# Three copies instead of two for the tile one-hots and their weights in a graph-network kernel

**Profiler page.** The page is one execution under the profiler, slowest core; times in us unless marked ns, Lnnn a source line. Parts: engine busy times, 40 slices in busy tenths (PEclk is TensorE's granted clock), DMA queues, the critical chain, the costliest instruction groups (busy, mean ns, idle before and its releaser), DMA issues.

```text
span 6280.4 us, 148642 instructions
## 1 busy us (share of the span) xinstructions
PE 5162.0 (82%) x47405; PEld 3866.4 (62%) x47405; DVE 4270.4 (68%) x14186; ACT 3084.0 (49%) x7697; POOL 4038.9 (64%) x4177
## 2 busy tenths in 40 slices
PE   3398899899898889998989898997888878888545
PEld 2266666666666666666666666666777777777522
DVE  7687878777888777777788777776454454444322
ACT  1155454544554545444455445454666666666312
POOL 4777777767676666667667666667555565555610
PEclk7699999999999999999999999999999999999755
DMA  4232222222222222212222122211444444444310
GB/s 92 66 66 56 51 55 56 47 53 54 52 50 52 49 48 53 48 47 54 53 49 53 48 53 48 53 42 49 105 110 107 105 112 105 102 113 104 73 37 21
DMA packets 694369, 406.90 MB, mean 65 GB/s; under 512 B 550752, under 2 KB 563623, under 8 KB 693239
## 3 DMA queue, kind: packets, MB, share of 16 engines
q1 hardware_dynamic: 560489, 259.84, 17.7%
q0 software_dynamic: 133184, 138.25, 8.9%
HBM read 287.14 MB, written 110.61 MB: 63 GB/s over the span
## 4 chain that ended last, share of the span: by engine, by line
PE 60%; DVE 21%; issue 12%; DVEq 2%; ACT 2%; POOL 2%; DMA 0%; POOLq 0%; SPq 0%; ACTq 0%
PE PS L1352 22%; PE PS L1366 17%; PE PS L1397 8%; DVE wlo L1070 6%; PE PS L1389 6%; DVE Hs L1129 3%; DVE S L1105 2%; POOL sorted_d L570 2%; PE PS L1284 2%; DVE Xr L852 2%; PE PS L1282 2%; ACT VT L655 2%; DVE PS L846 1%; DVEq L758 1%; DVE VT L1137 1%
## 5 line engine op out<-in xcount | busy, mean ns | idle before, releaser
L570 POOL DMA_INDIRECT sorted_d<-S,sidx x3125 | 3043.5, 974 | 1297.3 <-issue 929.4
L1352 PE MATMUL PS<-khot,wlo 128*128 128x343 bf16 x12528 | 2074.7, 312 | 208.7 <-DVE wlo L1070 183.0
L655 ACT COPY VT<-PS 128x343 f32<-128x343 f32 x4176 | 1890.9, 475 | 688.4 <-PE PS L1352 678.4
L1352 PEld LDWEIGHTS PS<-khot,wlo 128*128 128x128 bf16 x12528 | 1097.1, 98 | 1113.3 <-ACT VT L655 430.7
L1366 PE MATMUL PS<-VT,Hs 128*64 128x126 f32 x22736 | 1321.3, 279 | 178.7 <-issue 125.8
L579 POOL DMA_INDIRECT S<-h_tab,gsrc_i x1037 | 990.7, 955 | 667.8 <-DMA gew<-in_edge_weight 368.2
L1366 PEld LDWEIGHTS PS<-VT,Hs 128*64 128x64 f32 x22736 | 1277.9, 141 | 231.0 <-issue 143.7
L1069 DVE TENSOR_SCALAR khot<-iota_k,acol 128x686 bf16<-128x686 f16 x2088 | 890.1, 426 | 690.7 <-PE PS L1352 685.5
L1070 DVE SCALAR_TENSOR_TENSOR wlo<-iota_b,acol,PS 128x384 bf16<-128x384 bf16 x2088 | 1260.0, 603 | 0.0
L1397 PE MATMUL PS<-Hs,S 128*65 128x128 f32 x7808 | 915.5, 274 | 103.3 <-DVE Hs L1129 100.7
L1397 PEld LDWEIGHTS PS<-Hs,S 128*65 128x65 f32 x7808 | 844.8, 138 | 170.3 <-issue 170.3
(11 more groups left out here) (271 smaller groups left out, 2517.5 us busy)
## 6 DMA issues: line engine op xcount, KB each, us to landing
S<-sorted_d SPq DMA_DIRECT2D x492, 260.0 KB
S<-in_edge_attr SPq DMA_DIRECT2D x125, 800.0 KB
sorted_d<-S,sidx POOLq DMA_INDIRECT x3125
S<-h_tab,gsrc_i POOLq DMA_INDIRECT x1037
h_tab<-Hs SPq DMA_DIRECT2D x7, 448.0 KB, 3.8
Hs<-rec_d SPq DMA_DIRECT2D x2, 1568.0 KB, 11.2
out<-VT SPq DMA_DIRECT2D x6, 448.0 KB, 3.5
src_c<-in_src SPq DMA_DIRECT2D x125, 12.5 KB
```

The costliest lines, as they stand in the source:

```text
L570: pool.indirect_dma_start(out=sorted_d, out_offset=bass.IndirectOffsetOnAxis(ap=sidx[:, q, t:t + 1], axis=0), in_=es[:, q, t, :], in_offse ...
L655: nc.scalar.copy(A_out[:, h * (B // 2):(h + 1) * (B // 2), k * SPAN:(k + 1) * SPAN], A_ps[(2 * k + h) % 3].rearrange("p (h d) -> p h d", d ...
L1352: last = mm(A_ps[(2 * k + h) % 3], wlo[:, k % 2, n, :], khot[:, k % 2, h * KH:(h + 1) * KH], start=(n == 0), stop=(n == 2))
```

**Starting point.**

- time, median of 3 runs (lowest to highest): 6286.36 us (6278.31 to 6288.03)
- the profiled execution: its time / its span: 6282.26 us / 6280.4 us
- busy: TensorE matmuls, weight loads: 5162.0 us (82%), 3866.4 us (62%)
- busy: VectorE, ScalarE, GpSimd: 4270.4 us (68%), 3084.0 us (49%), 4038.9 us (64%)
- granted TensorE clock, mean: 0.919 of full speed
- chain that ended last, by engine: PE 60%, DVE 21%, issue 12%

**Reference program.**

```python
h = jnp.maximum(_layernorm(x, axis=-1), 0.0)
hl = jnp.dot(h, W) + b
x = x + jax.ops.segment_sum(edge_weight[:, None] * hl[src], dst, num_segments=12500)

h = jnp.maximum(_layernorm(x, axis=-1), 0.0)
sums = jax.ops.segment_sum(edge_attr, src, num_segments=12500)
counts = jax.ops.segment_sum(jnp.ones(400000), src, num_segments=12500)
v_e = sums / jnp.maximum(counts, 1.0)[:, None]
comb = jnp.concatenate([h, v_e, global_attr[batch]], axis=1)   # batch is all zeros
out = _batchnorm(jax.nn.relu(comb @ W1 + b1), g1, bt1)
out = _batchnorm(jax.nn.relu(out @ W2 + b2), g2, bt2)
out = _batchnorm(jax.nn.relu(out @ W3 + b3), g3, bt3)
x = x + out
```

**Modification.**

`khot` and `wlo` get a third copy and are indexed by the tile's number modulo 3; VectorE's wait for TensorE's products is looser by one tile, and is left out for the very first tile. A batch has 18 tiles, a multiple of 3. To make room in SBUF, three tables of one row each (`beta_i`, `tau_i`, `bases_i`) now lie in one column range, on partitions 0, 32 and 64; so `tau_i` is computed on partition 32.

```diff
-assert CS * T == TT and ... and NB == BI * NI + 1 and TB <= P
+assert CS * T == TT and ... and NB == BI * NI + 1 and TB <= P and TA % 3 == 0
...
-        beta_i = sb("beta_i", [1, NP], i32)
-        tau_i = sb("tau_i", [1, NP], i32)
+        tables = sb("tables", [P, NP], i32)
+        beta_i = tables[0:1, :]
+        tau_i = tables[32:33, :]
+        bases_i = tables[64:65, 0:2 * RB]
...
-        bases_i = sb("bases_i", [1, 2 * RB], i32)
...
-        khot = sb("khot", [P, 2, KEY], bf16)
-        wlo = sb("wlo", [P, 2, 3, P], bf16)
+        khot = sb("khot", [P, 3, KEY], bf16)
+        wlo = sb("wlo", [P, 3, 3, P], bf16)
...
-            V.tensor_tensor(iotap_f[0:1, :], iotap_f[0:1, :], dup_ps[0:1, :], ALU.subtract)
+            V.tensor_tensor(iotap_f[32:33, :], iotap_f[32:33, :], dup_ps[32:33, :], ALU.subtract)
             fence()
-            V.tensor_scalar(tau_i[:, :], iotap_f[0:1, :], float(NU - 1), float(P), ALU.min, ALU.mult)
+            V.tensor_scalar(tau_i, iotap_f[32:33, :], float(NU - 1), float(P), ALU.min, ALU.mult)
...
-                    dve.wait_ge(s_ap, 2 * (TA * b + k) + 2)
-                    V.tensor_scalar(khot[:, k % 2, :], iota_k[:, :], acol[:, t:t + 1], None, ALU.is_equal)
-                    V.scalar_tensor_tensor(out=wlo[:, k % 2, :, :], ...
+                    if before is not None or k:
+                        dve.wait_ge(s_ap, 2 * (TA * b + k))
+                    V.tensor_scalar(khot[:, k % 3, :], iota_k[:, :], acol[:, t:t + 1], None, ALU.is_equal)
+                    V.scalar_tensor_tensor(out=wlo[:, k % 3, :, :], ...
...
-                            last = mm(A_ps[(2 * k + h) % 3], wlo[:, k % 2, n, :], khot[:, k % 2, h * KH:(h + 1) * KH],
+                            last = mm(A_ps[(2 * k + h) % 3], wlo[:, k % 3, n, :], khot[:, k % 3, h * KH:(h + 1) * KH],
```

More of the change, by code:

```diff
@@ L67 @@
 assert HU * HV >= B and HT % ST == 0
-assert CS * T == TT and TT * P == E and EG + NB * TA * P == E and RA <= P and NB == BI * NI + 1 and TB <= P
+assert CS * T == TT and TT * P == E and EG + NB * TA * P == E and RA <= P and NB == BI * NI + 1 and TB <= P and TA % 3 == 0
 assert UB * (NI + 2) == CS and UB == BI and NP - LR + 2 >= NU + B - 1 and 2 * NL + 6 < CA
@@ L469, in _ @@
                     sp.wait_ge(s_bso, 32)
-                    sp.dma_start(bases_i[:, :], basei_d.rearrange("(o c) f -> o (c f)", o=1)).then_inc(s_bl, 16)
+                    sp.dma_start(bases_i, basei_d.rearrange("(o c) f -> o (c f)", o=1)).then_inc(s_bl, 16)
                     with nc.allow_non_contiguous_dma(reason="one row for all partitions"):
@@ L1005, in _ @@
             V.tensor_scalar(bases2[:, :], beta_ps, float(P), 1.0, ALU.mult, ALU.add)
-            V.tensor_scalar(beta_i[:, :], beta_ps[0:1, :], float(P), None, ALU.mult)
-            V.tensor_tensor(iotap_f[0:1, :], iotap_f[0:1, :], dup_ps[0:1, :], ALU.subtract)
+            V.tensor_scalar(beta_i, beta_ps[0:1, :], float(P), None, ALU.mult)
+            V.tensor_tensor(iotap_f[32:33, :], iotap_f[32:33, :], dup_ps[32:33, :], ALU.subtract)
             fence()
-            V.tensor_scalar(tau_i[:, :], iotap_f[0:1, :], float(NU - 1), float(P), ALU.min, ALU.mult)
+            V.tensor_scalar(tau_i, iotap_f[32:33, :], float(NU - 1), float(P), ALU.min, ALU.mult)
             V.drain().then_inc(s_pt, 1)
@@ L1067, in tiles @@
                     t = j * TA + k
-                    dve.wait_ge(s_ap, 2 * (TA * b + k) + 2)
-                    V.tensor_scalar(khot[:, k % 2, :], iota_k[:, :], acol[:, t:t + 1], None, ALU.is_equal)
-                    V.scalar_tensor_tensor(out=wlo[:, k % 2, :, :], in0=iota_b[:, :].unsqueeze(1).broadcast_to([P, 3, P]),
+                    if before is not None or k:
+                        dve.wait_ge(s_ap, 2 * (TA * b + k))
+                    V.tensor_scalar(khot[:, k % 3, :], iota_k[:, :], acol[:, t:t + 1], None, ALU.is_equal)
+                    V.scalar_tensor_tensor(out=wlo[:, k % 3, :, :], in0=iota_b[:, :].unsqueeze(1).broadcast_to([P, 3, P]),
                                            scalar=acol[:, TB + t:TB + t + 1], in1=aT_ps[:, 2:5, t:t + 1].broadcast_to([P, 3, P]),
```

**Estimate beforehand.** The two-buffer exchange of TensorE and VectorE was taken to bound the loop; 5.3 waits a batch at 0.33 us, about 1.75 us over 115 batches, save about 200 us, giving 6080 us, with 5980 to 6190 us at 8 in 10.

**Effect.** Faster: a run takes 4.0% less time than it did.

The changed kernel takes 6035.49 us (median of 8 runs, 6033.66 to 6037.61) against 6287.17 us (8 runs, 6277.06 to 6292.6) before: a ratio of 0.9603, 95% interval 0.9593 to 0.9613, so 251.7 us less. The profiled execution's span is 6026.9 us against 6280.4, 253.5 us less.

What follows compares the result with a forecast made beforehand.

Steps and rivals of the forecast that it cites:

- The exchange bounds the loop before: TensorE and VectorE handing two buffers back and forth: two tiles take 2.15 us, though no engine needs that long.
- Two tiles will take 1.80 to 1.90 us, a gain of 0.33 us: Steady tile stretch: the third copy brings two tiles to ScalarE's 1.80 to about 1.90 us, 0.25 to 0.35 us less.
- TensorE waits for weights 5.3 times a batch, at 0.33 us each 1.75 us a batch and 200 us in all: TensorE's 457 weight waits in 3000 us, over 86 batches, scaled to the loop's 115 batches: about 200 us, all on the path.
- GpSimd's scatters are a floor, at some 360 us: GpSimd's scatters leave only 3.1 us a batch of waiting for VectorE, so the gain can't pass some 360 us.
- The way to the other side, scatters 5% longer under a denser VectorE: Engines wait elsewhere and each 972 ns scatter lengthens 5%: batch about 36 us, kernel near 6390 us; slower given 0.06.
- The tables cost nothing: The one-row tables' new place in SBUF: no cost seen in any profile row.

**Why the prediction was right in direction and too small in size.**

The main cause of the 251.7 us is the third tile of lead: VectorE may write the next one-hot and weights while TensorE still reads the last two. TensorE's waits for weights, 457 in a window of 3000 us, fell to 19. With three copies in place but VectorE's wait set back to two tiles, the kernel took 6290.15 us, 0.2% above the kernel before on the same chip. The size of the gain is set by GpSimd, whose scatters of edge rows run beside the tiles: with 125 more scatters, about 160 us of them, the changed kernel grew by 156.7 us (some 168 by its ratio to the kernel before) and the kernel before by 10.9 us.

- *The exchange bounds the loop before.* Right. TensorE's products, then one-hot, weights and products again took 2.15 us for two tiles; after the change 54 matmuls run without a gap. With only the one-hot in a third copy, nine tiles took 8.23 us in the chain, against 9.55 before and 7.93 with both copies; the compute, up to the end of the batches, kept 75% of its gain, and the kernel took 6051.7 us.
- *Two tiles will take 1.80 to 1.90 us, a gain of 0.33 us.* Too small: they take 1.76 us, a gain of 0.39. ScalarE's four copies in 1.80 us had been taken as its pace, but they hold the end of the last copy; in one stretch its 18 copies, two a tile, took 7.96 us, 0.88 us a tile. TensorE's nine tiles in 7.93 us and VectorE's one-hots go at 0.88 us too; the chain that ended last goes through TensorE, but no run separates the three.
- *TensorE waits for weights 5.3 times a batch, at 0.33 us each 1.75 us a batch and 200 us in all.* This is the term of the sum that was mis-sized. The compute gained 337.6 us up to the end of the batches, 2.94 us a batch. Only the waits that ended on VectorE's weights had been counted. Other pauses of the same batch ended on ScalarE's copies (in the chain before, TensorE stood still from 3094.16 to 3095.24 us until a copy of the tile's sums) and went too: in one batch of each trace, the first nine tiles fell from 9.73 us (3091.02 to 3100.75) to 8.66 (3059.79 to 3068.45), the last nine from 9.55 to 7.93. That is 2.69 us against the mean of 2.94; where the rest lies was not taken apart.
- *GpSimd's scatters are a floor, at some 360 us.* The mechanism was right, the size too high: the prediction took all of GpSimd's waiting for VectorE's positions, 3.1 us a batch, as what could be won, and its gain of 200 us did not reach that. Over the whole first half GpSimd waited 367.8 us for positions, which tell it where the edge rows go; 68.0 of them are still there after the change, nearly all in one wait at the start. Of the other 300 us, 16.2 went into longer scatters (3043.5 to 3059.7 us busy) and 22.2 into 75 more pauses between scatters that had been hidden in the waits. The last scatter came 260.9 us earlier, while the compute was ready 337.6 us earlier: VectorE then waited 58.78 us for the scatters' data, and ScalarE, for rows gathered behind the scatters, 94.52 us against 17.77 before.
- *The way to the other side, scatters 5% longer under a denser VectorE.* It was small at most: a scatter took 978 ns on average against 972 between 1000 and 4000 us, 0.6%, and 975 with VectorE's wait set back to two tiles, where it built about as many tiles as before. The price was also added up wrongly: 25 scatters 5% longer are 1.2 us a batch, some 140 us in 115 batches and a time near 6426 us, not 6390; and GpSimd's waits would have taken up longer scatters first, as they took up nearly all of the 125 added ones in the kernel before.
- *The tables cost nothing.* With VectorE's wait set back to two tiles, the kernel, which has the moved tables, was 0.03 to 0.38% above the kernel before; it also has the third copies, so this is no more than a bound.

The forecast of 6080 us thus missed by two errors that partly met: the compute's gain was set too low by nearly 140 us (337.6 against 200), and the floor, which took back 77 of it by the last scatter (337.6 against 260.9), was not in the sum. That the time fell inside the range of 5980 to 6190 us is in part luck: with the compute's whole gain the kernel would have ended near 5950 us (an estimate, 6287 less 337.6).

**What to carry to other kernels.**

When two engines alternate on two buffers and each shows a short wait for the other in every turn, look whether the turn takes the sum of the release chain and not the slowest engine's time. Here it did, 2.15 us for two tiles, and a third buffer brought it down to the engines' own 1.76; a third copy of the buffer that is written first, alone, kept three quarters of the compute's gain. Size the gain from the whole stretch (its tiles at the slowest engine's start-to-start, against its length in the chain) and not from the waits that end on one engine, since the others' waits go with them. Then take the next engine's pace, busy time plus its fixed pauses, as the bound: here the scatters' 32.06 us a batch decided, so faster tiles alone should win little more, and shorter scatters at first about 77 us, by which ScalarE's wait behind the last scatter grew (94.52 against 17.77 us; both are estimates and were not tried).

**What was not expected of the hardware.**

GpSimd's scatters do not take the same time in all these kernels, and not by how much VectorE has to do. Between 1000 and 4000 us the mean was 972 ns before, 975 with three copies but VectorE's wait set back to two tiles, 978 with both third copies in use and 986 with the one-hot's alone, though in the last kernel VectorE built fewer tiles than with both (1644 one-hots against 1692), and with the wait set back about as many as before (1546 against 1540). With the one-hot's alone the scatters were busy 3085.1 us in all, against 3059.7 with both, and the last one started at 4107.6 instead of 4084.2 us, 23.4 us later; that is about the 0.37% (23 us) between the two ratios, 0.9640 and 0.9603. The Trainium skill, "Advanced Engine Details and Errata", section "VectorE Performance Modes", notes that the second SBUF port of VectorE is shared with GpSimd, and that VectorE's two-port instructions and GpSimd's block each other. That would fit a dependence on when the two meet, but no run here isolates it; the cause stays open.
